# First head's queries placed by ScalarE, query products behind the second key score, variances' power ahead: a fused attention and feed-forward layer

## The chip, the cores and the metric

The kernel runs on one core of a Trainium2 chip. The metric is the device time of one execution in microseconds (us). The engines are TensorE (PE in the profile, its weight loads PEld), VectorE (DVE), ScalarE (ACT), GpSimd (POOL) and SyncE (SP, which here only issues transfers).

## The reference

The input x has 16 sequences of 512 tokens by 256 features, all float32. One layer adds to x an attention and a feed-forward part, both of the normalized x:

```
xn = (x - mean) / sqrt(var + 1e-5)
q = xn @ Wq.T                    # 8 heads of 64
latent = xn @ Wkv_down.T         # 64 wide
k, v = latent @ Wk_up.T, latent @ Wv_up.T
attn = softmax(q @ k.T / 8) @ v, all heads joined, @ Wo.T
fq(a) = a in blocks of 16 along the last axis, each scaled by max|a| / 6 and rounded to an FP4 grid
h = silu(fq(xn) @ fq(w_gate).T) * (fq(xn) @ fq(w_up).T)       # 704 wide
out = x + attn + fq(h) @ fq(w_down).T
```

## The kernel before

The weights are folded first: the query and key projections into one matrix per head that leads to the 64-wide latent space, the value and output projections into one matrix per head. Then the work is a software pipeline of 128 slots, one for each pair of a sequence and a head, and six slots for the tail. Slot t does these things, each for another piece of work: the exponentials and key scores of head t; the maximum scores of head t + 2 (a row maximum is taken ahead of the exponential); the gate and up projections of half a chunk of 128 tokens; the feed-forward block's quantization; in every even slot the weighting of a pair of heads (`po`), the denominators' product and their reciprocal, and the statistics and normalization of a chunk; in every odd slot the queries of a pair of heads, the down projection of a chunk, and the turning of a chunk. Slots 2 and 3 of eight add the output projection, slots 4 and 6 the latents of the next sequence.

Each engine's order is written out by hand in a function `slot(t)`, and the engines meet through semaphores. An engine executes its instructions in this order, so an instruction that waits holds all that stand behind it. The products of precise operands are computed in three parts (high times high, high times low, low times high): `limbs`, line 1082. So most tiles have a rounded high part, written by ScalarE, and a low part, the difference, written by VectorE.

The path of a pair of queries in an odd slot is this. TensorE's `queries` writes 128 rows (two heads of 64) to the bank `m1`. ScalarE's `queries_high` copies it to `qp_hi` (L696). VectorE's `queries_low` writes `qp_lo` (L927). SyncE's `place_query` (L414, L416) moves each head by transfers: `q_hi` of a head holds the same 64 rows twice, in rows 0 to 63 and 64 to 127, so two transfers for it, and one for `q_lo`. The first head of the pair is used by the maximum scores (`query_scores`, L1230) at the start of the next slot, the second one slot later. A maximum score goes to one of two banks `mx`, so each waits until VectorE has taken the row maximum (L838) of the score two before it. The gate projection (`into_hidden`) stands behind maximum scores 0 and 1 in TensorE's order.

ScalarE's order in an odd slot ends with exp 0 (L721), `queries_high`, exp 1, exp 2, exp 3 and the turned chunk's high part. VectorE's order in an odd slot has row maxima 0 and 1, the hidden block's products and scales, `queries_low`, the down projection's sum (L979), row maxima 2 and 3, and the scaling of the weighted pair (L990). In an even slot the reciprocal (L972) stands in place of the queries' low part, and the chunk's normalization `xn` (L900) and scales follow row maxima 2 and 3.

GpSimd sums a head's four exponentials in `key_sum` (L571, three additions; the last of a head in the next slot), splits the scaled pair (`on_lo`, L581), rounds the hidden block (L588, L590, L496) and, every second slot, takes the power -1/2 of a chunk's variances (`chunk_rstd`, L550), which the normalization needs, and multiplies the normalized chunk by its scales' inverse (`x_norm`, L496). Semaphore waits that matter here:

```
pe.wait_ge(mx_taken, u.n(CH, qc - 1))
pe.wait_ge(q_hi_placed[u.c % 2], m.n(2 * 16, 2 * 16))
dve.wait_ge(rstd_step, n.n(1, 1))
pool.wait_ge(x_scales, n.n(SCALE_STEPS, SCALE_STEPS))
```

They are, in this order: a maximum score waits for the row maximum of the score two before it; score 0 for the head's queries to be placed; the chunk's normalization for the power; the chunk's ratio for the chunk's scales.

Of the kernel before, what the change touches and what calls it, by code (L numbers as in the profile page):

```python
# [21 lines left out]
ACT = mybir.ActivationFunctionType  # L22
AX = mybir.AxisListType
F32 = mybir.dt.float32
# [48 lines left out]
def transformer_layer(nc, x, Wq, Wkv_down, Wk_up, Wv_up, Wo, w_gate, w_up, w_down, out):  # L73
# [18 lines left out]
    with ExitStack() as ctx:  # L92
# [3 lines left out]
        def sem(name):  # L96
            return ctx.enter_context(nc.semaphore(name))
# [130 lines left out]
        q_psum = sem("q_psum")  # L228
        q_hi_done = sem("q_hi_done")
        q_lo_done = sem("q_lo_done")  # L230
        q_hi_placed = [sem(f"q_hi_placed{b}") for b in range(2)]
        q_lo_placed = [sem(f"q_lo_placed{b}") for b in range(2)]
        mx_psum = sem("mx_psum")
        mx_taken = sem("mx_taken")
# [69 lines left out]
        def split_pair(t):  # L304

            return weighed_pair(t.plus(-2))
# [65 lines left out]
        def _(sp):  # L372
# [34 lines left out]
            def place_query(m, u):  # L407

                h = 2 * m.c % QH + u
                sp.wait_ge(q_hi_done, m.n(1, 1))  # L410
                if u and m.over(2).any():
                    sp.wait_ge(st_psum, m.n(2 * CH, -2 * CH))
                for v in range(2):
                    sp.dma_start(q_hi[v * R:(v + 1) * R, h, :].bitcast(F32), qp_hi[u * R:(u + 1) * R, :].bitcast(F32)).then_inc(q_hi_placed[u], 16)  # L414
                sp.wait_ge(q_lo_done, m.n(1, 1))
                sp.dma_start(q_lo[0:R, h, :].bitcast(F32), qp_lo[u * R:(u + 1) * R, :].bitcast(F32)).then_inc(q_lo_placed[u], 16)  # L416

# [65 lines left out]
        def _(pool):  # L483
# [63 lines left out]
            def chunk_rstd(n):  # L547

                pool.wait_ge(stats_step, n.n(4, 4))
                pool.tensor_tensor(rstd[:, n.c % 2, 1:2], rstd[:, n.c % 2, 0:1], minus_half[:, 0:1],  # L550
                                   ALU.pow).then_inc(rstd_step, 1)
# [21 lines left out]
            def slot(t):  # L573
                w = t.plus(-1)
                if w.within(SLOTS):
                    add_keys(w, 3)
                m = split_pair(t)
                if m is not None:

                    pool.wait_ge(on_hi_done, m.n(1, 1))  # L580
                    pool.tensor_tensor(on_lo[:, m.c % PAIRS, :], on[:, :], on_hi[:, m.c % PAIRS, :].bitcast(F32),  # L581
                                       ALU.subtract).then_inc(on_lo_done, 1)
                if w.within(SLOTS):

                    pool.wait_ge(h_magic_done, w.n(1, 1))
                    if w.any(1, -1):
                        pool.wait_ge(ht_psum, w.n(1, -1))
                    pool.tensor_tensor(h_norm[:, :], h_norm[:, :], h_magic[:, :], ALU.add).then_inc(h_round, 1)  # L588
                    pool.wait_ge(h_round, w.n(1, 1))
                    pool.tensor_tensor(h_norm[:, :], h_norm[:, :], h_magic[:, :], ALU.subtract).then_inc(h_grid, 1)  # L590
                    pool.wait_ge(h_grid, w.n(1, 1))
                    times_blocks(hq[:, w.c % 2, 0:HALF], h_norm[:, :], h_small[:, w.c % 2, 1, :]).then_inc(hq_done, 1)
                n = norm_chunk(w)
                if n is not None:
                    chunk_quant(n)
                n = norm_chunk(t)
                if n is not None:
                    chunk_rstd(n)
                if t.within(SLOTS):

                    if t.any():
                        pool.wait_ge(hq_done, t.n())
                    pool.wait_ge(h_scales, t.n(SCALE_STEPS, SCALE_STEPS))
                    times_blocks(h_norm[:, :], hid[:, t.c % 2, :], h_small[:, t.c % 2, 3, :]).then_inc(h_norm_done, 1)
                if n is not None:
                    chunk_ratio(n)
                if t.within(SLOTS):
                    add_keys(t, 1)
                    add_keys(t, 2)
# [34 lines left out]
        def _(act):  # L644
# [44 lines left out]
            def queries_high(m):  # L689

                act.wait_ge(q_psum, m.n(1, 1))

                if m.any():
                    for u in range(2):
                        act.wait_ge(q_hi_placed[u], m.n(2 * 16))
                act.activation(qp_hi[:, :], m1[:, :], ACT.Copy).then_inc(q_hi_done, 1)  # L696

            def tokens_part(s, bank):
# [13 lines left out]
            def slot(t):  # L712
                def exp(kc):
                    if t.within(SLOTS):
                        act.wait_ge(st_psum, t.n(CH, kc + 1))

                        if t.over(2).any(CH, kc + 1 - CH):
                            act.wait_ge(pv_done, t.over(2).n(CH, kc + 1 - CH))
                        if kc == 0 and t.any(CH - 1, 1 - CH):
                            act.wait_ge(sum_step, t.n(CH - 1, 1 - CH))  # L720
                        act.activation(probs[:, t.c % 2, kc, :], st[kc % 2][:, :], ACT.Exp).then_inc(exp_done, 1)  # L721

                if t.within(SLOTS):

                    act.wait_ge(gate_psum, t.n(1, 1))

                    if t.any(1, -1):
                        act.wait_ge(h_norm_done, t.n(1, -1))
                    act.activation(hid[:, t.c % 2, :], m1[:, 0:HALF], ACT.Tanh, scale=0.5).then_inc(tanh_done, 1)  # L729
                u = t.plus(1)  # L730
                if u.within(SLOTS):
                    negate(u)
                u = t.plus(-2)
                if u.within(SLOTS):
                    act.wait_ge(ht_psum, u.n(1, 1))
                    act.activation(ht_hi[:, u.c % 4, :, :], m2[:, 0:NB * P].rearrange("p (k q) -> p k q", k=NB),
                                   ACT.Copy).then_inc(ht_hi_done, 1)
                w = t.plus(-1)
                if w.within(SLOTS):
                    act.wait_ge(h_norm_done, w.n(1, 1))  # L740
                    act.activation(hid[:, w.c % 2, :], h_norm[:, :], ACT.Square, scale=MAGIC_SQUARE).then_inc(h_square, 1)
                    act.wait_ge(h_square, w.n(1, 1))
                    act.activation(h_magic[:, :], hid[:, w.c % 2, :], ACT.Copy, bias=MAGIC_LEAST).then_inc(h_magic_done, 1)  # L743
                n = norm_chunk(w)
                if n is not None:
                    chunk_magic(n)
                m = split_pair(t)
                if m is not None:

                    act.wait_ge(on_done, m.n(1, 1))  # L750

                    if m.over(PAIRS).any(2):
                        act.wait_ge(wov_psum, m.over(PAIRS).n(2))
                    act.activation(on_hi[:, m.c % PAIRS, :], on[:, :], ACT.Copy).then_inc(on_hi_done, 1)  # L754
                exp(0)
                m = q_pair(t)
                if m is not None:
                    queries_high(m)
                exp(1)
                exp(2)  # L760
                exp(3)
                s = lat_seq(t)
                if s is not None:
                    latents_high(s, m0)
                n = next_chunk(t)
                if n is not None:
                    turned_high(n, m2)
                s = ltok_seq(t)
                if s is not None:
                    tokens_part(s, m0)  # L770
# [306 lines left out]
        def _(pe):  # L1077
# [141 lines left out]
            def query_scores(t, qc):  # L1219

                u = t.plus(2)
                if u.within(SLOTS):
                    s, m = u.over(H), u.over(2)
                    if qc == 0:
                        pe.wait_ge(q_hi_placed[u.c % 2], m.n(2 * 16, 2 * 16))
                        pe.wait_ge(lat_hi_done, s.n(2, 2))
                        pe.wait_ge(lat_lo_done, s.n(1, 1))
                    if u.any(CH, qc - 1):
                        pe.wait_ge(mx_taken, u.n(CH, qc - 1))
                    pe.matmul(mx[qc % 2][:, :], q_hi[:, u.c % QH, qc * P:(qc + 1) * P], lat[:, s.c % 2, :],  # L1230
                              start=True, stop=True).then_inc(mx_psum, 1)
# [80 lines left out]
            def slot(t):  # L1312
# [5 lines left out]
                weigh(t)  # L1318
                weights_sum(t)
                key_scores(t, 0)  # L1320
                if q_pair(t) is not None:

                    if t.within(SLOTS):
                        pe.wait_ge(silu_done, t.n(1, 1))
                    else:
                        m1_free(t.plus(-1))
                        m1_free(t.plus(-2))
                m = q_pair(t)
                if m is not None:
                    queries(m)  # L1330
                key_scores(t, 1)
                d = down_chunk(t)
                if d is not None:

# [121 lines left out]
```

## Time and profile before

| | |
|---|---|
| time, median of 3 runs | 1445.34 us (1444.95 to 1447.39) |
| the profiled execution's time | 1445.94 us |
| its span, first to last instruction | 1444.1 us |
| TensorE busy | 1375.4 us (95%) |
| GpSimd busy | 1205.8 us (83%) |
| VectorE busy | 1188.5 us (82%) |
| ScalarE busy | 710.0 us (49%) |
| TensorE's granted clock, mean | 0.987 of 2.4 GHz |

Matmuls are pipelined, so a busy TensorE is not one at its peak. In the rows below, times are us from the span's start, or durations. "x16" is a count of instructions merged in one row. A bracket at a row's end is the idle time of the engine before it and what ended it.

### The profile page before, as it was taken

Reading aid. Unit: us, or ns where it says so; the run is one execution under the profiler, and the core shown is the slowest. Engines: PE = TensorE matmul, PEld = TensorE weight load, DVE = VectorE, ACT = ScalarE, POOL = GpSimd, SP = SyncE. Lnnn points to the kernel's source line nnn. Section 1 sums busy time; section 2 is a strip of 40 time slices with the busy share of each in tenths; the row PEclk is TensorE's granted clock in tenths of the full one; section 3 lists DMA queues with packets and bytes.
Section 4 is the critical chain, followed back from the end, with each engine's and each line's share of the span. In section 5 each row is a group of like instructions: output and inputs, shape, how many; then the busy total and the mean of one; then the engine's idle time right before and its main releaser. Section 6 shows DMA issues by size and latency. Waiting matters only on the chain.

```text
span 1444.1 us, 25366 instructions
## 1 busy us (share of the span) xinstructions
PE 1375.4 (95%) x7908; PEld 1024.4 (71%) x7908; DVE 1188.5 (82%) x2415; ACT 710.0 (49%) x1549; POOL 1205.8 (83%) x1302
## 2 busy tenths in 40 slices
PE   3689999999999999999999999999999999999996
PEld 3457677777777777776867777686777777677775
DVE  8878888887888888788888888879788888977662
ACT  4545445454545545454454544545455454545441
POOL 6788888888888889889888888988888888877773
PEclk8799999999999999999999999999999999999998
DMA  4222132122223222212322222222321321222120
GB/s 129 56 66 70 45 86 73 55 74 77 63 60 88 69 58 74 78 50 73 85 57 74 74 63 63 74 69 59 87 67 48 85 74 55 65 70 63 49 60 30
DMA packets 73572, 98.06 MB, mean 68 GB/s; under 512 B 12768, under 2 KB 40160, under 8 KB 73440
## 3 DMA queue, kind: packets, MB, share of 16 engines
q1 hardware_dynamic: 73440, 96.45, 24.9%
q8 instruction: 65, 1.06, 0.3%
q14 instruction: 67, 0.55, 0.1%
HBM read 37.16 MB, written 8.65 MB: 32 GB/s over the span
## 4 chain that ended last, share of the span: by engine, by line
PE 54%; POOL 28%; DVE 9%; issue 5%; ACT 1%; DMA 1%; SPq 1%; POOLq 0%; DVEq 0%; ACTq 0%
PE m L1082 26%; POOL key_sum L571 13%; PE po L1294 8%; PE mx L1230 5%; PE st L1259 5%; PE st L1260 4%; POOL h_norm L590 2%; POOL h_norm L588 2%; POOL hq L496 2%; PE m L1308 2%; DVE inv_den L972 2%; PE m L1244 2%; POOL h_norm L496 2%; DVE xn L900 1%; DVE row_max L838 1%
## 5 line engine op out<-in xcount | busy, mean ns | idle before, releaser
L721 ACT ACTIVATE probs<-st 128x512 f32<-128x512 f32 x512 | 284.3, 594 | 311.6 <-PE st L1260 311.6
L571 POOL TENSOR_TENSOR key_sum<-key_sum,probs 128x512 f32<-128x512 f32 x256 | 329.1, 1286 | 36.7
L838 DVE TENSOR_REDUCE row_max<-mx 128x1 f32<-128x512 f32 x512 | 322.6, 671 | 0.7 <-PE mx L1230 0.2
L1294 PE MATMUL po<-probs,lat_tok 128*64 128x512 f32 x1024 | 233.8, 598 | 0.0
L1259 PE MATMUL st<-q_hi,lat 128*128 128x512 f32 x512 | 217.3, 424 | 0.7 <-ACT probs L721 0.5
L1260 PE MATMUL st<-q_lo,lat 65*128 65x512 f32 x512 | 203.1, 397 | 0.0
L1230 PE MATMUL mx<-lat,q_hi 128*128 128x512 f32 x512 | 176.3, 420 | 12.8 <-DVE row_max L838 4.6
L1082 PE MATMUL m<-wgu_hi,xt_hi 128*128 128x352 f32 x512 | 168.3, 329 | 5.6 <-DVE lat_tok L933 2.9
L1082 PE MATMUL m<-wgu_hi,xt_lo 128*128 128x352 f32 x512 | 165.6, 323 | 0.0
L1082 PE MATMUL m<-wgu_lo,xt_hi 128*128 128x352 f32 x512 | 165.6, 323 | 0.0
L571 POOL TENSOR_TENSOR key_sum<-probs 128x512 f32<-128x512 f32 x128 | 164.3, 1284 | 0.0
L729 ACT ACTIVATE hid<-m 128x352 f32<-128x352 f32 x128 | 59.5, 465 | 210.3 <-PE m L1082 210.3
L1294 PEld LDWEIGHTS po<-probs,lat_tok 128*64 128x64 f32 x1024 | 67.8, 136 | 123.9 <-issue 123.9
L1259 PEld LDWEIGHTS st<-q_hi,lat 128*128 128x128 f32 x512 | 96.3, 188 | 64.8 <-ACT probs L721 26.2
L972 DVE RECIPROCAL inv_den<-m 128x256 f32<-128x256 f32 x64 | 111.6, 1744 | 36.1 <-PE m L1308 36.1
L581 POOL TENSOR_TENSOR on_lo<-on,on_hi 128x512 fp32r<-128x512 f32 x64 | 81.7, 1277 | 55.2 <-ACT on_hi L754 55.1
L1230 PEld LDWEIGHTS mx<-lat,q_hi 128*128 128x128 f32 x512 | 88.8, 191 | 44.3 <-issue 11.9
L588 POOL TENSOR_TENSOR h_norm<-h_norm,h_magic 128x352 f32<-128x352 f32 x128 | 111.3, 869 | 9.5 <-ACT h_magic L743 9.5
L590 POOL TENSOR_TENSOR h_norm<-h_norm,h_magic 128x352 f32<-128x352 f32 x128 | 109.9, 859 | 10.0
L1082 PE MATMUL m<-wd_hi,ht_hi 128*128 128x256 f32 x384 | 109.5, 285 | 0.8 <-DVE acc L1006 0.8
L1082 PE MATMUL m<-wd_hi,ht_lo 128*128 128x256 f32 x384 | 109.4, 285 | 0.0
L1082 PE MATMUL m<-wd_lo,ht_hi 128*128 128x256 f32 x384 | 109.3, 285 | 0.0
(178 smaller groups left out, 3310.6 us busy)
## 6 DMA issues: line engine op xcount, KB each, us to landing
q_hi<-qp_hi SPq DMA_DIRECT2D x256, 128.0 KB, 2.3
q_lo<-qp_lo SPq DMA_DIRECT2D x128, 128.0 KB, 2.4
inv_b<-inv_rows SPq DMA_DIRECT2D x128, 128.0 KB, 2.8
x_in<-in_L_attn_x_dram SPq DMA_DIRECT2D x64, 128.0 KB, 2.3
acc<-in_L_attn_x_dram SPq DMA_DIRECT2D x64, 128.0 KB, 2.1
out_dram<-acc SPq DMA_DIRECT2D x32, 256.0 KB, 2.6
q_lo<-neg_max SPq DMA_DIRECT2D x128, 2.0 KB
inv_rows<-inv_den SPq DMA_DIRECT2D x64, 4.0 KB
```

What stands on the lines that cost most here:

```text
L571: pool.tensor_tensor(total, first, last, ALU.add).then_inc(sum_step, 1)
L581: pool.tensor_tensor(on_lo[:, m.c % PAIRS, :], on[:, :], on_hi[:, m.c % PAIRS, :].bitcast(F32), ALU.subtract).then_inc(on_lo_done, 1)
L588: pool.tensor_tensor(h_norm[:, :], h_norm[:, :], h_magic[:, :], ALU.add).then_inc(h_round, 1)
L590: pool.tensor_tensor(h_norm[:, :], h_norm[:, :], h_magic[:, :], ALU.subtract).then_inc(h_grid, 1)
L721: act.activation(probs[:, t.c % 2, kc, :], st[kc % 2][:, :], ACT.Exp).then_inc(exp_done, 1)
L838: dve.tensor_reduce(row_max[:, u.c % 2, qc:qc + 1], mx[qc % 2][:, :], AX.X, ALU.max).then_inc(mx_taken, 1)
L972: dve.reciprocal(inv_den[:, m.c % 2, :], m2[:, 0:T // 2]).then_inc(inv_done, 1)
L1082: last = pe.matmul(dst, a, b, start=(n == 0), stop=(n == len(ms) - 1))
L1230: pe.matmul(mx[qc % 2][:, :], q_hi[:, u.c % QH, qc * P:(qc + 1) * P], lat[:, s.c % 2, :], start=True, stop=True).then_inc(mx_psum, 1)
L1259: pe.matmul(st[kc % 2][:, :], lat[:, s.c % 2, keys], q_hi[:, h, :], start=True, stop=False)
L1260: pe.matmul(st[kc % 2][:, :], lat1[:, s.c % 2, keys], q_lo[:, h, :], start=False, stop=True).then_inc(st_psum, 1)
L1294: last = pe.matmul(po[v * R:(v + 1) * R, :], lat_tok[:, s.c % 2, kc, 0:R], probs[:, v, kc, :], start=(kc == 0), stop=(kc == CH - 1))
```

## The change

Three edits. First, the first head of each pair of queries is placed by ScalarE: two copies of 64 rows from the bank `m1`, one to rows 0 to 63 and one to rows 64 to 127 of `q_hi`, ahead of the copy to `qp_hi`; its two transfers are gone, the second head's remain. Second, the query products move behind the second key score in TensorE's order, and `queries_high` behind exp 1 in ScalarE's. Third, GpSimd's power of the variances moves from behind the rounding of the hidden block to directly behind the last key sum.

```diff
 place_query (SyncE)
-                for v in range(2):
-                    sp.dma_start(q_hi[v * R:(v + 1) * R, h, :].bitcast(F32), qp_hi[u * R:(u + 1) * R, :].bitcast(F32)).then_inc(q_hi_placed[u], 16)
+                if u:
+                    for v in range(2):
+                        sp.dma_start(q_hi[v * R:(v + 1) * R, h, :].bitcast(F32), qp_hi[R:P, :].bitcast(F32)).then_inc(q_hi_placed, 16)
 slot (GpSimd)
                 if w.within(SLOTS):
                     add_keys(w, 3)
+                n = norm_chunk(t)
+                if n is not None:
+                    chunk_rstd(n)
                 m = split_pair(t)
...
                 n = norm_chunk(t)
-                if n is not None:
-                    chunk_rstd(n)
 queries_high (ScalarE)
                 act.wait_ge(q_psum, m.n(1, 1))
+                h = 2 * m.c % QH
+                if m.over(2).any():
+                    act.wait_ge(st_psum, m.n(2 * CH, -3 * CH))
+                for v in range(2):
+                    act.activation(q_hi[v * R:(v + 1) * R, h, :], m1[0:R, :], ACT.Copy).then_inc(q_hi_first, 1)
                 if m.any():
-                    for u in range(2):
-                        act.wait_ge(q_hi_placed[u], m.n(2 * 16))
+                    act.wait_ge(q_hi_placed, m.n(2 * 16))
                 act.activation(qp_hi[:, :], m1[:, :], ACT.Copy).then_inc(q_hi_done, 1)
 slot (ScalarE)
                 exp(0)
+                exp(1)
                 m = q_pair(t)
                 if m is not None:
                     queries_high(m)
-                exp(1)
                 exp(2)
 query_scores (TensorE)
-                        pe.wait_ge(q_hi_placed[u.c % 2], m.n(2 * 16, 2 * 16))
+                        if u.c % 2:
+                            pe.wait_ge(q_hi_placed, m.n(2 * 16, 2 * 16))
+                        else:
+                            pe.wait_ge(q_hi_first, m.n(2, 2))
 slot (TensorE)
                 key_scores(t, 0)
+                key_scores(t, 1)
                 if q_pair(t) is not None:
...
                     queries(m)
-                key_scores(t, 1)
```

## Rows read from the trace of the kernel before

**Rows 1.** The profile's page, part 4: shares of the chain by engine.

```profile
PE 54%; POOL 28%; DVE 9%; issue 5%; ACT 1%; DMA 1%; SPq 1%; POOLq 0%; DVEq 0%; ACTq 0%
```

**Rows 2.** The chain, 718 to 806 us: start, length, what.

```profile
726.35 1.60 DVE inv_den L972
...
764.43 1.28 POOL key_sum L571
...
765.85 0.64 PE m L1308 x8
...
804.33 0.64 PE mx L1230 x2
```

**Rows 3.** Waits over the span: who for whom, us in total, times, longest.

```profile
POOL x_norm L496 <- DVE x_small L826: 71.6, 57, 1.7
...
DVE qp_lo L927 <- ACT qp_hi L696: 37.3, 44, 1.6
...
PEld mx L1230 <- DMA q_hi<-qp_hi: 10.2, 28, 1.5
...
DVE xn L900 <- POOL rstd L550: 9.4, 14, 0.7
...
PE mx L1230 <- DMA q_hi<-qp_hi: 3.5, 4, 1.2
```

**Rows 4.** ScalarE's timeline, end of slot 68 and slot 69: start, duration, what.

```profile
794.90 0.60 ACT L686 ACTIVATE lat<-m 128x512 fp32r<-128x512 f32 x1 [0.77 <-PE m L1082]
795.40 0.58 ACT L687 ACTIVATE lat<-m 64x512 fp32r<-64x512 f32 x1
...
800.27 0.58 ACT L721 ACTIVATE probs<-st 128x512 f32<-128x512 f32 x1
800.74 0.59 ACT L696 ACTIVATE qp_hi<-m 128x512 fp32r<-128x512 f32 x1
801.22 0.60 ACT L721 ACTIVATE probs<-st 128x512 f32<-128x512 f32 x1
803.45 1.09 ACT L721 ACTIVATE probs<-st 128x512 f32<-128x512 f32 x2 [1.63 <-PE st L1260]
```

**Rows 5.** VectorE's timeline, slot 69.

```profile
801.37 0.69 DVE L927 TENSOR_TENSOR qp_lo<-m,qp_hi 128x512 fp32r<-128x512 f32 x1 [0.92 <-ACT qp_hi L696]
802.59 0.42 DVE L979 TENSOR_TENSOR acc<-m,acc 128x256 f32<-128x256 f32 x1 [0.53 <-PE m L1082]
802.93 1.28 DVE L838 TENSOR_REDUCE row_max<-mx 128x1 f32<-128x512 f32 x2
```

**Rows 6.** TensorE's timeline, starts of slots 70 and 73, denominators of 74.

```profile
804.24 0.73 PE L1230 MATMUL mx<-lat,q_hi 128*128 128x512 f32 x2
804.81 0.32 PE L1082 MATMUL m<-wgu_hi,xt_hi 128*128 128x352 f32 x1
...
834.19 1.00 PE L1230 MATMUL mx<-lat,q_hi 128*128 128x512 f32 x2 [0.19 <-DVE row_max L838]
835.03 0.32 PE L1082 MATMUL m<-wgu_hi,xt_hi 128*128 128x352 f32 x1
...
851.10 0.64 PE L1308 MATMUL m<-key_sum,ones 128*32 128x256 f32 x8 [0.41 <-POOL key_sum L571]
```

**Rows 7.** VectorE's timeline, end of slot 72.

```profile
833.42 1.22 DVE L838 TENSOR_REDUCE row_max<-mx 128x1 f32<-128x512 f32 x2
834.71 0.87 DVE L900 TENSOR_SCALAR xn<-x_in,mean_var,rstd 128x256 f32<-128x256 f32 x1
```

**Rows 8.** GpSimd's timeline, slot 72.

```profile
834.12 0.55 POOL L550 TENSOR_TENSOR rstd<-rstd,minus_half 128x1 f32<-128x1 f32 x1
834.64 0.79 POOL L496 TENSOR_TENSOR h_norm<-hid,h_small 128x352 f32<-128x352 f32 x1
836.67 0.62 POOL L496 TENSOR_TENSOR x_norm<-xn,x_small 128x256 f32<-128x256 f32 x1 [1.25 <-DVE x_small L826]
```

**Rows 9.** VectorE's timeline, start of the program.

```profile
44.66 0.69 DVE L927 TENSOR_TENSOR qp_lo<-m,qp_hi 128x512 fp32r<-128x512 f32 x1 [1.59 <-ACT qp_hi L696]
```

More of the change, by code:

```diff
@@ L230, in transformer_layer @@
         q_lo_done = sem("q_lo_done")
-        q_hi_placed = [sem(f"q_hi_placed{b}") for b in range(2)]
+        q_hi_placed = sem("q_hi_placed")
+        q_hi_first = sem("q_hi_first")
         q_lo_placed = [sem(f"q_lo_placed{b}") for b in range(2)]
```

## Prediction

> **What bounds the kernel now.** The profile's page comes first. Its chain of what ended last is 54% TensorE and 28% GpSimd [rows 1], so no single engine sets the pace throughout, and an average over the span would mislead. The next view is the chain in order of time over one sequence, eight slots of the pipeline or some 85 us (from the denominators' product at 765.85 [rows 2] to the same product of the next sequence at 851.10 [rows 6]). The reader is to see a change of owner [rows 2]. From the denominators of slot 62 the path goes through VectorE's reciprocal into GpSimd, whose sums and products run one after the other until 765.85, where TensorE waits for the last key sum. From there to the end of the window the path is TensorE alone, which hardly stops. So each sequence has a GpSimd-paced half (slots 6, 7, 0, 1 of eight, slot 62 being a slot 6) and a TensorE-paced half (2 to 5). A microsecond lost by TensorE in its half costs a microsecond; in the other half there is some cover. The table of waits then says what there is to win, and the timelines of one odd slot (69) and one even slot (72) say in what order things come.
>
> **What the change takes away.** TensorE's first maximum score of an even slot waits for the transfer of the first head's queries: 28 and 4 waits, 13.7 us in all, the longest 1.5 us [rows 3]. That is the ceiling, 0.95% of the time; the transfers are gone from SyncE's queue too (128 of 256), but nothing on the path waits for that queue otherwise. VectorE waits 9.4 us for the power of the variances, 14 times [rows 3]; GpSimd 71.6 us for the chunk's scales, 57 times, about 1.25 us each [rows 3].
>
> **What it adds, ScalarE.** In an odd slot ScalarE now does exp 0, exp 1, two 64-row copies, the 128-row high part qp_hi, then exp 2 and 3. In slot 69 exp 0 starts at 800.27, qp_hi at 800.74, exp 1 at 801.22 [rows 4]: one step is 0.48 us. The copies are new, and nothing in the trace writes rows 0 to 63 to other rows; the nearest rows are the latents' two copies, 128 and then 64 rows of 512, 0.60 and 0.58 us long and 0.50 us apart [rows 4]. Half the rows cost the same, so I take 0.50 each. From below: half of a step, 0.24, if rows counted; from above, 0.60, the whole duration with no overlap. Then exp 1 starts at 800.74, the copies at 801.22 and 801.72, and qp_hi at 802.22: 1.48 us later (0.96 to 1.68). The first head's queries are in place at about 802.3, far ahead of 804.24, when the maximum scores start [rows 6]: that wait goes. Exp 2 starts at 803.45 after a long idle time [rows 4], so ScalarE still reaches it in time. TensorE's queries end later only by the key score put ahead of them, and before ScalarE gets to them.
>
> **Who waits for the later qp_hi.** VectorE, in its program's order. The low part qp_lo stands behind qp_hi and ahead of the down projection's sum and the row maxima 2 and 3 of the slot. In slot 69 qp_lo starts at 801.37 after an idle time of 0.92 us; the down sum at 802.59 after 0.53 us of idle time for TensorE; the two maxima at 802.93, for 1.28 us [rows 5]. With qp_lo at 802.85 its 0.69 us end at 803.54; with the usual 0.08 us of overlap the down sum starts at 803.46, 0.87 later: the 0.53 us of cover is used up. The maxima then run from 803.80 to 805.08. The next slot's maximum scores reuse their two banks: score 0 waits for maximum 2, score 1 for maximum 3, and the gate projection stands behind both. Slot 73 shows what that looks like: maxima from 833.42 for 1.22 us, so to 834.64 [rows 7], and the gate at 835.03 [rows 6], 0.39 us after. So the gate of slot 70 starts at about 805.47, against 804.81 now, when it waits for the transfer [rows 6]. The transfer's wait is replaced by a longer one for the maxima: **0.65 us lost per such boundary**. With copies of 0.24 us it is still 0.14; with 0.60 it is 0.86.
>
> **How often it counts.** Four odd slots in eight. Slot 3 is followed by the output projection, 24 matmuls, and has cover. Slot 5 (here 69) ends in the TensorE half, and its 0.65 counts in full. Slots 7 and 1 lie in the GpSimd half: TensorE waits there at the end (0.41 us at 851.10 [rows 6]), and the second key score, now ahead of the queries, covers some of their wait for VectorE. I count these two at nothing beyond the shift they inherit; bounds 0 and 0.25 us per sequence, since two losses of 0.65 can exceed that cover. Some 15 sequences have slot 5 in the steady part: 15 x 0.65 = 9.8 us.
>
> **The power.** GpSimd's work is the same; the power only moves ahead. In slot 72 it starts at 834.12, the product behind it at 834.64; VectorE's normalization starts at 834.71, takes 0.87 us, and the chunk's ratio follows at 836.67 after 1.25 us idle [rows 7, 8]. The normalization needs both the power and the maxima, which end at 834.64. Moved ahead, the power (0.55) pushes the product before it to the same 834.7, so the product behind starts when it did. VectorE reaches the normalization when its maxima are done, by then later than 834.7: I take no gain. Bound: see the first rival.
>
> **The rest.** At the start VectorE idles 1.59 us for the first qp_hi [rows 9]; two copies ahead of it add up to 1.0 us to a path that runs through it; I take 0.7. The few long waits for a transfer, which slots outside the pattern have, are won back: I take 1.5 us (0 to 7, what 13.7 leaves when 32 common waits of 0.2 go off).
>
> **Sum.** 9.8 + 0.7 - 1.5 = 9.0 us on the profiled execution's 1445.94, 1454.9; that execution lies 0.6 above the median of the runs, so 1454.3. I forecast 1454.
>
> **Rivals.**
> *Faster: the early power lets VectorE in ahead of GpSimd's product.* The normalization of slot 72 lasts 0.87 us and ends 0.15 us after the product that started just before it [rows 7, 8]: it seems to wait for the whole product. Today it can never start ahead of that product, as the power it needs comes directly before. If it does, it runs about 0.4 us alone, the scales follow, and GpSimd's 1.25 us shrink by 0.3 to 0.6. Two even slots of the GpSimd half give 0.6 to 1.2 us a sequence; above 0.65 it outweighs the boundary. At 0.9 the sum on the median is 1445.3 - 15 x 0.25 + 0.7 - 1.5 = 1441; at 1.2, 1436. Against it: it decides at 834.7, with the maxima's end at 834.64, and any lateness of TensorE loses it.
> The Trainium skill (SBUF — State Buffer, "SBUF: two separate sides") says that VectorE and GpSimd share a port pair, which whichever instruction starts first holds to its end. The normalization's end 0.15 us behind the product agrees. With VectorE first by that rule the sum would be this rival's 1441; with the order of the rows, GpSimd first, it stays at 1454.
> *No change:* copies near 0.24 us, or the two effects even: 1443 to 1448.
> *Slower still:* boundaries 7 and 1 cost their 0.25 too: 15 x 0.25 more, 1458. Speaks for it that both run through the same queue of ScalarE and VectorE.
> *It does not do what it says:* the transfer's wait was small anyway, so that this alone gives no more than 3 us; it is inside the first two.
>
> **Chances.** Forecast 0.57, slower still 0.12, no change 0.13, faster rival 0.18. Range: 1440 (part of the faster rival) to 1459. The forecast's own range is 1449 to 1458 (0.35 to 0.8 us per boundary). A measurement of this kernel tells about 0.2%, 2.9 us, from no change: slower 0.69, same 0.13, faster 0.18.
>
> **What would show it.** Right: waits of the maximum scores for a transfer nearly gone, those for row maxima grown to 0.4 to 0.8 us at slots 0, 2 and 6 of eight; VectorE's wait for qp_hi from 37.3 to some 100 us; its wait for TensorE before the down sum nearly gone; the copies 0.5 us apart. Wrong: gates of slot 6 no later after the queries than now; GpSimd's 71.6 us clearly shrunk; copies well under 0.5 us.

## The result: 1.7% slower, three times the forecast loss

The changed kernel takes 1470.15 us (median of 4 runs, 1469.48 to 1470.53) against 1445.27 us for the kernel before beside it (4 runs, 1444.95 to 1447.39). The ratio is 1.0168, with a 95% interval of 1.0151 to 1.0186. The direction was forecast. The size was not: 24.9 us were lost where 8.7 were expected, and the time lies outside the range. The profiled execution took 1470.34 us, its span is 1468.5 us, and TensorE's mean granted clock is 0.986, as good as before's 0.987.

In the lines of the changed kernel the code has moved a little: exp is L728, the placements L700, the copy to `qp_hi` L703, `qp_lo` L934, the down sum L986, the row maxima L845, the maximum scores L1240, the products of `limbs` L1089. First the chain's shares by engine, which answer to [rows 1]:

```profile
PE 67%; ACT 14%; DVE 10%; issue 6%; POOL 2%; DVEq 0%; DMA 0%; ACTq 0%; POOLq 0%; SPq 0%
```

GpSimd, which held 28%, holds 2%, and ScalarE has gone from 1% to 14%. So the GpSimd-paced half of the sequence is gone, and something new paces it. The chain in order of time (start, length, what), over the stretch that answers to [rows 2], says what:

```profile
729.49 0.47 ACT q_hi L700
...
729.98 0.59 ACT q_hi L700
...
730.60 0.61 ACT qp_hi L703
...
731.23 0.04 DVE qp_lo L934
...
731.84 0.41 DVE acc L986
732.25 0.61 DVE row_max L845
...
733.00 0.47 PE mx L1240
...
752.87 0.61 DVE row_max L845
...
753.61 0.47 PE mx L1240
...
773.09 0.61 DVE row_max L845
...
773.83 0.47 PE mx L1240
```

The path runs from ScalarE's two placements and `qp_hi` through VectorE's low part, down sum and row maximum back to TensorE's maximum score. It does so at 733.00, the boundary after slot 61 (a slot 5 of eight), and again at 753.61 and 773.83, after slots 7 and 1 of eight, the two that the prediction counted at nothing. The waits (who for whom, us in total, times, longest) answer to [rows 3]:

```profile
DVE qp_lo L934 <- ACT qp_hi L703: 145.2, 63, 3.2
...
POOL x_norm L498 <- DVE x_small L833: 73.5, 57, 2.5
...
PE mx L1240 <- DVE row_max L845: 25.9, 48, 1.9
...
PEld mx L1240 <- DVE row_max L845: 24.4, 69, 1.1
...
DVE acc L986 <- PE m L1089: 5.8, 4, 2.6
```

The maximum scores no longer wait for a transfer. They wait 50 us for row maxima (13.2 us before), and VectorE's wait for `qp_hi` has grown from 37.3 to 145.2 us. Slot 69 in detail, in the timelines of ScalarE, VectorE and TensorE (start, duration, what, and in brackets the idle time before), answering to [rows 4], [rows 5] and [rows 6]:

```profile
815.36 1.07 ACT L728 ACTIVATE probs<-st 128x512 f32<-128x512 f32 x2
816.31 1.20 ACT L700 ACTIVATE q_hi<-m 64x512 fp32r<-64x512 f32 x2
817.53 0.60 ACT L703 ACTIVATE qp_hi<-m 128x512 fp32r<-128x512 f32 x1
818.57 1.09 ACT L728 ACTIVATE probs<-st 128x512 f32<-128x512 f32 x2 [0.44 <-PE st L1270]
```

```profile
818.16 0.69 DVE L934 TENSOR_TENSOR qp_lo<-m,qp_hi 128x512 fp32r<-128x512 f32 x1 [2.72 <-ACT qp_hi L703]
818.77 0.41 DVE L986 TENSOR_TENSOR acc<-m,acc 128x256 f32<-128x256 f32 x1
819.10 1.28 DVE L845 TENSOR_REDUCE row_max<-mx 128x1 f32<-128x512 f32 x2
```

```profile
819.93 1.00 PE L1240 MATMUL mx<-lat,q_hi 128*128 128x512 f32 x2 [0.49 <-DVE row_max L845]
820.77 0.32 PE L1089 MATMUL m<-wgu_hi,xt_hi 128*128 128x352 f32 x1
```

From exp 0 to `qp_hi` it is 817.53 - 815.36 = 2.17 us, against 0.47 before: 1.70 later. The down sum's idle time of 0.53 us is used up, the maxima end at 820.38, and the gate starts 0.39 later.

To see where the loss falls, take the start of each slot's gate (the first product behind the slot's maximum score 1 in TensorE's timeline) and the step from it to the next slot's gate. The table holds medians over eleven sequences in the steady part, in us; the last column is the median period of eight slots. The last five rows belong to the experiments.

| kernel | 0 | 1 | 2 | 3 | 4 | 5 | 6 | 7 | period |
|---|---|---|---|---|---|---|---|---|---|
| before | 10.33 | 9.54 | 12.91 | 12.07 | 10.90 | 9.67 | 10.03 | 9.88 | 85.30 |
| after | 10.04 | 10.18 | 12.43 | 12.17 | 10.91 | 10.52 | 10.03 | 10.54 | 86.90 |
| order_only | 10.03 | 9.84 | 12.45 | 12.11 | 10.90 | 10.16 | 10.04 | 10.28 | 85.79 |
| place_only | 10.04 | 9.70 | 12.67 | 12.08 | 10.90 | 10.05 | 10.03 | 10.14 | 85.68 |
| power_only | 10.02 | 9.34 | 12.78 | 12.07 | 10.90 | 9.65 | 10.03 | 9.93 | 84.73 |
| low_behind_maxima | 10.14 | 9.38 | 12.61 | 12.11 | 10.90 | 9.73 | 10.13 | 9.77 | 84.77 |
| late_power | 10.03 | 9.38 | 12.93 | 12.07 | 10.90 | 9.51 | 10.03 | 9.88 | 84.73 |

After against before: slot 5 loses 0.85, slot 7 loses 0.66, slot 1 loses 0.64; slot 2 gives back 0.48 and slot 0 gives back 0.29. The period grows by 1.60. By absolute gate times the loss is 0.5 us at slot 2 of the program, 3.4 at slot 5, 5.5 at slot 16, and 19.0 more by slot 112, twelve sequences later (1.58 each); after that nothing is added.

### The profile page after: what moved, and what is told of

The parts are those of the page before. It is cut to its first block, busy times and chain, and to the rows that moved or that the text cites. A ratio compares the mean times of both kernels' runs of the same rounds, so it can differ in the third digit from the quotient of the medians.

```text
span 1468.5 us, 25429 instructions
## 1 busy us (share of the span) xinstructions
PE 1390.1 (95%) x7908; PEld 1028.0 (70%) x7908; DVE 1147.6 (78%) x2415; ACT 783.6 (53%) x1677; POOL 1209.4 (82%) x1302
## 4 chain that ended last, share of the span: by engine, by line
PE 67%; ACT 14%; DVE 10%; issue 6%; POOL 2%; DVEq 0%; DMA 0%; ACTq 0%; POOLq 0%; SPq 0%
PE m L1089 28%; PE po L1304 15%; PE mx L1240 8%; PE st L1269 5%; PE st L1270 4%; ACT q_hi L700 3%; DVE row_max L845 3%; PE m L1254 3%; PE m L1318 2%; ACT probs L728 2%; ACT qp_hi L703 2%; ACT h_magic L750 2%; DVE inv_den L979 2%; ACT hid L748 1%; ACT ht_hi L743 1%
## 5 line engine op out<-in xcount | busy, mean ns | idle before, releaser
L728 ACT ACTIVATE probs<-st 128x512 f32<-128x512 f32 x512 | 277.0, 593 | 228.1 <-PE st L1270 228.1
L845 DVE TENSOR_REDUCE row_max<-mx 128x1 f32<-128x512 f32 x512 | 322.5, 671 | 0.7
L1240 PE MATMUL mx<-lat,q_hi 128*128 128x512 f32 x512 | 186.9, 426 | 32.9 <-DVE row_max L845 25.9
L1089 PE MATMUL m<-wgu_hi,xt_hi 128*128 128x352 f32 x512 | 169.2, 330 | 2.2
L1089 PE MATMUL m<-wgu_lo,xt_hi 128*128 128x352 f32 x512 | 166.5, 325 | 0.0
L1089 PE MATMUL m<-wgu_hi,xt_lo 128*128 128x352 f32 x512 | 166.4, 325 | 0.0
L934 DVE TENSOR_TENSOR qp_lo<-m,qp_hi 128x512 fp32r<-128x512 f32 x64 | 44.3, 692 | 145.2 <-ACT qp_hi L703 145.2
L1240 PEld LDWEIGHTS mx<-lat,q_hi 128*128 128x128 f32 x512 | 90.8, 190 | 80.7 <-issue 43.3
L1089 PE MATMUL m<-wd_hi,ht_hi 128*128 128x256 f32 x384 | 109.3, 285 | 0.8 <-DVE acc L1013 0.8
L1089 PE MATMUL m<-wd_lo,ht_hi 128*128 128x256 f32 x384 | 109.3, 285 | 0.0
```

The costliest lines, as they stand in the source:

```text
L845: dve.tensor_reduce(row_max[:, u.c % 2, qc:qc + 1], mx[qc % 2][:, :], AX.X, ALU.max).then_inc(mx_taken, 1)
L1089: last = pe.matmul(dst, a, b, start=(n == 0), stop=(n == len(ms) - 1))
```

## The experiments

**The three edits alone.** power_only makes the third edit alone:

```diff
 slot (GpSimd)
+                n = norm_chunk(t)
+                if n is not None:
+                    chunk_rstd(n)
                 m = split_pair(t)
```

> The kernel before with the third edit alone (the power directly behind the last key sum). Queue theory (the whole loss is qp_hi late in ScalarE's queue, carried by VectorE's order to the row maxima): no loss, 1441 to 1448 us, VectorE's 9.4 us of waiting for the power gone, GpSimd's 71.6 us of waiting for the chunk's scales little changed. Power theory (the early power holds up GpSimd's split and rounding, and so the rest): a part of the 24.9 us, over 1450 us.

Measured: 1438.10 us, ratio 0.9936 (0.9923 to 0.9948). The edit that I had counted at nothing is a gain of 0.64%, more than either theory allowed. The wait of GpSimd for the chunk's scales falls from 71.6 us to this:

```profile
POOL x_norm L496 <- DVE x_small L827: 53.7, 57, 1.7
```

The slot that answers to [rows 7] and [rows 8] shows how, first in GpSimd's timeline, then in VectorE's:

```profile
829.12 0.79 POOL L496 TENSOR_TENSOR hq<-h_norm,h_small 128x352 f32<-128x352 f32 x1
829.98 0.79 POOL L496 TENSOR_TENSOR h_norm<-hid,h_small 128x352 f32<-128x352 f32 x1
831.23 0.62 POOL L496 TENSOR_TENSOR x_norm<-xn,x_small 128x256 f32<-128x256 f32 x1 [0.46 <-DVE x_small L827]
```

```profile
829.50 0.55 DVE L901 TENSOR_SCALAR xn<-x_in,mean_var,rstd 128x256 f32<-128x256 f32 x1
```

Before, the normalization ends 0.15 us behind the product `h_norm` that was running when it began (835.58 against 835.43). Here it begins one product earlier, under `hq`, and ends 0.14 behind that one (830.05 against 829.91), so GpSimd waits 0.46 us where it waited 1.25. That is the faster rival's mechanism in part: VectorE gets in ahead of the product that held it before, but is often held by the one before that. Over the whole trace, 56 of 64 normalizations of the kernel before begin under `h_norm`; here 14 do, 28 begin under `hq`, and 19 under no GpSimd instruction (0.40 us each, as the median). The Trainium skill (SBUF — State Buffer, "SBUF: two separate sides") says that VectorE and GpSimd share one pair of ports, which a VectorE instruction in a two-port mode (or one with two inputs in SBUF) and a GpSimd instruction lock against each other: whichever started first holds it until it ends. These traces agree: an end 0.14 to 0.15 us behind GpSimd's in 54 of the 56 in the kernel before, and in 41 of the 42 here. The other three began in the product's last 0.10 to 0.22 us and took their 0.40.

order_only makes the second edit alone, with all transfers kept:

```diff
 slot (ScalarE)
                 exp(0)
+                exp(1)
...
                     queries_high(m)
-                exp(1)
 slot (TensorE)
                 key_scores(t, 0)
+                key_scores(t, 1)
...
                     queries(m)
-                key_scores(t, 1)
```

> The kernel before with the second edit alone: the query products behind the second key score, qp_hi behind exp 1, all transfers kept. Queue theory: qp_hi starts 0.48 us later, which the 0.53 us of cover ahead of the down sum takes up, but the first head's transfers start 0.48 us later as well, so the maximum scores wait longer for them at slots 0, 2 and 6 of eight: 1448 to 1458 us, waits for row maxima not grown. Order theory (the moved key score itself loses time on TensorE): most of the loss, over 1462 us.

Measured: 1456.72 us, ratio 1.0063 (1.0049 to 1.0077). `qp_hi` starts 0.96 us behind exp 0, 0.49 later than before, and everything behind it is late, the transfers first. Its waits:

```profile
PEld mx L1230 <- DMA q_hi<-qp_hi: 35.8, 47, 2.5
...
PE mx L1230 <- DMA q_hi<-qp_hi: 23.8, 45, 2.2
```

13.7 us of waits for the transfer became 59.6. So the first edit has to make up for the second.

place_only makes the first edit alone, with `queries_high` still behind exp 0:

```diff
 queries_high (ScalarE)
                 act.wait_ge(q_psum, m.n(1, 1))
+                for v in range(2):
+                    act.activation(q_hi[v * R:(v + 1) * R, h, :], m1[0:R, :], ACT.Copy).then_inc(q_hi_first, 1)
...
                 act.activation(qp_hi[:, :], m1[:, :], ACT.Copy).then_inc(q_hi_done, 1)
```

> The kernel before with the first edit alone: two placements ahead of qp_hi, exp 1 still behind it. Queue theory: qp_hi 1.2 us later, the down sum 0.6 to 0.7 us later, each of the boundaries 6, 0 and 2 of eight 0.4 us longer than before: 1452 to 1463 us. Power and order theories: no loss, 1440 to 1448 us, as the transfer's wait is gone.

Measured: 1451.48 us, ratio 1.0026 (1.0017 to 1.0035): a loss of 3.9 us against 1447.63 for the kernel before beside it, where 7 to 18 were expected. Slot 5 grows by the expected 0.4, but slots 7 and 1 by 0.42 together, and slots 2 and 0 give back 0.53. ScalarE's timeline in slot 69:

```profile
803.58 0.58 ACT L727 ACTIVATE probs<-st 128x512 f32<-128x512 f32 x1
804.06 1.19 ACT L699 ACTIVATE q_hi<-m 64x512 fp32r<-64x512 f32 x2
805.27 0.60 ACT L702 ACTIVATE qp_hi<-m 128x512 fp32r<-128x512 f32 x1
```

The placements make `qp_hi` 1.22 us later (1.69 against 0.47), and slot 5 grows by 0.38. In the changed kernel the lateness is 0.48 more (1.70) and slot 5 grows by 0.85, 0.47 more: once the cover is gone, each tenth of lateness costs a tenth.

The three ratios add to +0.25%; together the edits give +1.68%. Without the power, the other two add to +0.89%. order_place, the changed kernel without the early power, says how the power enters:

```diff
 slot (GpSimd)
-                n = norm_chunk(t)
-                if n is not None:
-                    chunk_rstd(n)
                 m = split_pair(t)
...
                 n = norm_chunk(t)
+                if n is not None:
+                    chunk_rstd(n)
```

> The changed kernel without its third edit (the power where it was). Theory that TensorE's path through qp_hi and the row maxima now sets the pace in both halves: GpSimd has slack, and the early power gains nothing there, so the time stays within 3 us of the changed kernel's, 1467 to 1475 us. Theory that the early power still gives its 9 us: 1478 us or more. Theory that the power works against the other two edits: under 1465 us.

Measured: 1472.30 us, ratio 1.0175 (1.0161 to 1.0188), period 86.92: not to be told from the changed kernel, and nearly twice the 0.89%, which fits a cover that each edit alone could draw on and that only counts once. The power's 0.64% is worth nothing behind the late queries, since GpSimd sets no pace there.

**Which order carries the lateness.** low_behind_maxima is the changed kernel with VectorE's low part moved behind the slot's row maxima 2 and 3:

```diff
 slot (VectorE)
-                m = q_pair(t)
-                if m is not None:
-                    queries_low(m)
...
                 max_rows(t, 3)
+                m = q_pair(t)
+                if m is not None:
+                    queries_low(m)
```

> The changed kernel with one line of VectorE's order moved: the queries' low part behind the slot's last two row maxima instead of ahead of the down sum. ScalarE's queue and its late qp_hi stay. Theory that VectorE's order carries the lateness to TensorE: the row maxima come on time, only the gate's wait for the low part stays, and 12 to 30 us come back: 1440 to 1458 us. Theory that ScalarE's work itself, or late exps, costs: 1465 to 1475 us.

Measured: 1439.60 us, ratio 0.9948 (0.9933 to 0.9963). ScalarE still does everything late, and 30 us come back. VectorE's timeline in slot 69, and the waits:

```profile
799.02 0.42 DVE L983 TENSOR_TENSOR acc<-m,acc 128x256 f32<-128x256 f32 x1 [2.21 <-PE m L1089]
799.36 1.28 DVE L845 TENSOR_REDUCE row_max<-mx 128x1 f32<-128x512 f32 x2
800.56 0.68 DVE L934 TENSOR_TENSOR qp_lo<-m,qp_hi 128x512 fp32r<-128x512 f32 x1
```

```profile
POOL x_norm L498 <- DVE x_small L833: 53.7, 57, 1.7
PEld m L1089 <- DVE qp_lo L934: 20.6, 47, 1.1
PEld mx L1240 <- DVE row_max L845: 9.5, 25, 1.1
```

The down sum waits for TensorE again and the maxima follow at once. The waits for row maxima are back near the before's, and GpSimd's wait is power_only's 53.7: the early power pays as soon as TensorE is on time. `qp_lo` now holds up a weight load instead (20.6 us), and slots 3 and 5 keep 0.04 and 0.06 of their loss.

**Placing without lateness.** place_late leaves the kernel before in order, with `qp_hi` behind exp 0, and has ScalarE fill the first head's `q_hi` behind exp 1, from `qp_hi`, in place of the two transfers:

```diff
 slot (ScalarE)
                     queries_high(m)
                 exp(1)
+                if m is not None:
+                    queries_first(m)
 queries_first (ScalarE), new
+                for v in range(2):
+                    act.activation(q_hi[v * R:(v + 1) * R, h, :], qp_hi[0:R, :].bitcast(F32), ACT.Copy).then_inc(q_hi_first, 1)
```

> The first edit alone, but qp_hi keeps its place behind exp 0, and the two placements come behind exp 1, copied from qp_hi, in the 1.6 us in which ScalarE idles before exp 2. Queue theory: qp_hi and VectorE's order as before, the wait for the transfer gone: no loss, 1436 to 1445 us, and waits of the maximum scores for row maxima no larger than before. A theory in which the placements themselves cost (more work on ScalarE, exps late): over 1450 us.

Measured: 1446.49 us, ratio 0.9993 (0.9984 to 1.0002): no difference, and not the gain that was expected. The waits for the transfer are gone and slot 5 is 0.20 shorter, but the chain's shares show who takes that back:

```profile
PE 51%; POOL 31%; DVE 9%; issue 6%; ACT 1%; POOLq 0%; DMA 0%; SPq 0%; DVEq 0%; ACTq 0%
```

GpSimd, 28% before, has 31%: its half starts sooner and ends when it did. Slot 0 grows from 10.33 to 10.54.

late_power adds the early power to place_late (the diff of power_only).

> The placements behind exp 1, copied from qp_hi, and the early power; the order of key score and queries as before. Theory that the late placement shortens TensorE's half and the power GpSimd's, and that each was held back by the other half: both add up, 1428 to 1437 us. Theory that the placement gives nothing: as with the power alone, 1437 to 1441 us.

Measured: 1436.83 us, ratio 0.9932 (0.9919 to 0.9944). Its median is the lowest of the study, and it beats the kernel before and the changed one, but its gain is power_only's within the intervals: the placement adds nothing that can be told from none. Its period is the same 84.73: the 0.14 us that the placement wins in slot 5 are lost in slot 2 (12.93 against 12.78), where TensorE's denominators wait for GpSimd's key sum (5.1 us in all in power_only):

```profile
PE m L1326 <- POOL key_sum L573: 9.2, 17, 1.9
```

late_power_keys adds to it the second key score ahead of the queries in TensorE's order alone.

> As late_power, and on TensorE alone the second key score ahead of the query products (ScalarE's order stays exp 0, qp_hi, exp 1). Theory that this covers the queries' wait for VectorE (7.5 us in all before) and that the queries still end before ScalarE comes to them: 0 to 6 us under late_power. Theory that the later queries make qp_hi late: above late_power.

Measured: 1437.32 us, ratio 0.9933 (0.9920 to 0.9945). Slot 1 falls to 9.15 and slot 2 grows to 13.13: again given back to GpSimd, as the denominators' wait for the key sum grows to 11.8 us.

**Why the placements don't overlap.** waits_first is the changed kernel with ScalarE's wait for the second head's transfers put ahead of the placements, so that no wait stands between the second placement and `qp_hi`:

```diff
 queries_high (ScalarE)
-                for v in range(2):
-                    act.activation(q_hi[v * R:(v + 1) * R, h, :], m1[0:R, :], ACT.Copy).then_inc(q_hi_first, 1)
                 if m.any():
                     act.wait_ge(q_hi_placed, m.n(2 * 16))
+                for v in range(2):
+                    act.activation(q_hi[v * R:(v + 1) * R, h, :], m1[0:R, :], ACT.Copy).then_inc(q_hi_first, 1)
                 act.activation(qp_hi[:, :], m1[:, :], ACT.Copy).then_inc(q_hi_done, 1)
```

> The changed kernel with ScalarE's wait for the second head's transfers put ahead of the two placements instead of between them and qp_hi. Theory that a wait between two instructions of ScalarE keeps them from overlapping (the step from the second placement to qp_hi is 0.62 us, not 0.50): qp_hi 0.1 us earlier, three boundaries a sequence, 3 to 6 us less than the changed kernel, 1464 to 1467 us. Theory that a placement of 64 rows across partitions does not overlap what follows, wait or not: as the changed kernel, 1468 to 1472 us, step still 0.6.

Measured: 1468.44 us, ratio 1.0145 (1.0132 to 1.0158). The interval overlaps the changed kernel's, so the time decides nothing; the chain's rows do (start, length, what):

```profile
814.46 0.47 ACT q_hi L702
...
814.96 0.59 ACT q_hi L702
...
815.58 0.61 ACT qp_hi L703
```

From the second placement to `qp_hi` it is still 0.62 us. The wait is not the reason.

**Filling GpSimd's wait.** power_ratio is power_only with the first key sum of an even slot put ahead of the chunk's ratio, so that GpSimd sums where it would wait:

```diff
 slot (GpSimd)
+                if t.within(SLOTS):
+                    add_keys(t, 1)
...
-                    add_keys(t, 1)
```

> The kernel before with the early power, and GpSimd's first key sum of an even slot ahead of the chunk's ratio, so that it fills the time in which GpSimd waits for the chunk's scales (53.7 us in all with the early power). Theory that GpSimd still sets the pace of its half: 1424 to 1435 us, this wait under 20 us. Theory that TensorE's own path sets it now: as the power alone, 1436 to 1440 us.

Measured: 1459.08 us, ratio 1.0074 (1.0060 to 1.0088): a miss. The instructions of one tile, `xn` (duration in ns, least, median, most), first in power_only, then in power_ratio:

```profile
L901 DVE TENSOR_SCALAR xn<-x_in,mean_var,rstd x60: 403/578/956, 38.8 to 1253.1; 128x256 f32<-128x256 f32 x60
```

```profile
L902 DVE TENSOR_SCALAR xn<-x_in,mean_var,rstd x60: 402/1317/1537, 38.8 to 1276.1; 128x256 f32<-128x256 f32 x60
```

The normalization's median is 1.32 us where it was 0.58. Of 64, 19 begin under the 1.29 us key sum that now runs there and end 0.15 behind it. Another 17 begin 0.05 to 0.10 us ahead of that key sum, in the last moments of the product before it, and also end 0.15 behind it. One of these, with GpSimd's next instructions:

```profile
842.08 1.49 DVE L902 TENSOR_SCALAR xn<-x_in,mean_var,rstd 128x256 f32<-128x256 f32 x1
```

```profile
842.13 1.28 POOL L571 TENSOR_TENSOR key_sum<-probs 128x512 f32<-128x512 f32 x1
844.66 0.62 POOL L496 TENSOR_TENSOR x_norm<-xn,x_small 128x256 f32<-128x256 f32 x1 [1.25 <-DVE x_small L828]
```

The seven that begin 0.11 to 0.16 us ahead of the key sum run their 0.40 us. By the recorded starts, then, the rule quoted above does not hold in those 17 cases: VectorE started first and was held all the same. Here it needs a lead of some 0.1 us. Held, VectorE delivers the scales late, so GpSimd's wait comes back behind the key sum: 54.1 us in all, not under 20. VectorE's share of the chain goes from 10 to 17%, and TensorE's waits for `lat_tok`, which VectorE writes behind the normalization, grow from 12.7 to 33.1 us. Two more kernels add this edit to late_power: late_power_ratio alone, and late_power_ratio_tok with VectorE's sum of the latents' tokens moved ahead of the normalization too.

> late_power with the same move of the first key sum. Theory that the late placement gained nothing because GpSimd's half took it back at the denominators of slot 2: with GpSimd's wait filled, the transfer's wait gone shows now, 2 to 6 us under power_ratio. Theory that the placement gives nothing: equal to power_ratio within 1.5 us.

> late_power_ratio, and VectorE's sum of the turned latents ahead of the chunk's normalization instead of behind it, as TensorE waits 0.6 us for it once a sequence. Theory that TensorE's path sets the pace there: 3 to 9 us under late_power_ratio. Theory that the normalization then comes late and holds up GpSimd: no less.

Measured: 1441.47 us, ratio 0.9958 (0.9946 to 0.9970), and 1446.86 us, ratio 0.9996 (0.9987 to 1.0004). Both lose against late_power, though GpSimd's wait for the scales falls from 53.5 to 37.7 and 48.7 us. The first was expected 2 to 6 us under power_ratio and lies 17.6 under. The number of normalizations that the key sum holds goes with the time: 15 of 64 at 1441.47, 29 at 1446.86, 36 at 1459.08 in power_ratio. The wait was not idle time to be filled for nothing: it kept VectorE's normalization free of GpSimd. How much of each loss is that hold-up was not separated.

## Why the prediction missed

The mechanism was right: a later `qp_hi` holds up VectorE's queue, the next slot's maximum scores wait for row maxima, and the loss of TensorE's half counts in full. Also right were the gate 0.39 us behind the maxima, the transfer's waits gone, and the down sum's wait nearly gone (46.3 us in 64 waits, now 5.8 in 4). These missed:

- **Slots 7 and 1.** The step that failed most is "I count these two at nothing beyond the shift they inherit; bounds 0 and 0.25 us per sequence". They cost 0.66 and 0.64, and 0.48 and 0.29 come back in slots 2 and 0. The rows held a better price: TensorE's spare time there was 0.41 us [rows 6], once a sequence, and two losses of 0.65 were set against it. That leaves 0.89, not 0.25. Put into the sum, 15 x (0.65 + 0.89) + 0.7 - 1.5 = 22.3, and 1445.94 + 22.3 - 0.6 = 1467.6. That this comes near 1470.15 is in part luck: by the table 0.77 came back, not 0.41, so the two cost 0.53 net, and the terms below make up for it. The rival "slower still" named the place and was mis-sized by the same bound. That the cover is limited, whatever is lost, is seen in the steps: slot 2 gives back 0.46 in order_only, where slots 7 and 1 lose 0.70 together, and 0.48 in the changed kernel, where they lose 1.30.
- **The boundary's 0.65.** It measured 0.85. Copies "0.50 each", 0.50 apart, were taken from the latents' pair; they start 0.61 apart, with no overlap, so `qp_hi` was 1.70 late, not 1.48, just past the upper bound of 1.68. That bound's own price was 0.86.
- **The power.** "I take no gain" is right for the changed kernel (order_place) but its reason is not: alone, the edit is worth 0.64%, and the normalization does get in one product sooner. With the late queries GpSimd is off the path, and the gain has nowhere to go. In the table the late queries and the early power both shorten slots 0 and 2, by 0.29 and 0.48 and by 0.31 and 0.13: they draw on the same time of GpSimd's half, so the effects don't add.
- **The start.** The 0.7 us fits the first boundary alone (0.5 at slot 2). By slot 5 it is 3.4: at the starts of slots 2 and 4 TensorE waits 1.94 us for row maxima, where it waited 1.24 for the transfer. So the loss builds up in the first slots too, and 1.6 us a sequence follow.

The term for the long waits, 1.5 us, was not measured by itself. The forecast's own range was also added up too wide: 0.35 to 0.8 us per boundary, by its terms, give 1449.8 to 1456.5, not 1449 to 1458.

## What to carry to other kernels

When a copy is put ahead of another, follow each in-order queue behind it until something has spare time, and charge all losses of a period against that spare time once, not each loss against all of it. If a late producer has to stay, move its consumer behind what the bottleneck waits for: one place in VectorE's order was worth 30 us here. An edit that gains in one half of a period is worth nothing while another edit has moved the pace out of that half, so time the edits apart.

## What the hardware showed that was not expected

Two 64-row copies from a bank, one to the same rows and one 64 rows further, take 1.20 us, and the next copy starts 0.61 to 0.62 us behind the second one's start, while exps next to them, 0.58 to 0.60 long, start 0.48 apart. The Trainium skill (ScalarE: Activation LUTs, "What ACT_TABLE_LOAD costs") says that ACTIVATEs back to back overlap by about 93 ns; the trace agrees for exps, which overlap by 0.10 to 0.11, and not for these copies. The copies from `qp_hi` in place_late (1.28 us for two) don't overlap either, so it is not the bank. Nor is it the 64 rows: the first placement, to its own rows, starts 0.48 behind exp 1, and the latents' 64-row copy, also to its own rows, is overlapped by the copy behind it in the one place of the kernel before where one follows at once:

```profile
37.83 0.58 ACT L687 ACTIVATE lat<-m 64x512 fp32r<-64x512 f32 x1
38.30 0.58 ACT L649 ACTIVATE wgu_hi<-st 128x512 fp32r<-128x512 f32 x1
```

What does not overlap is the shifted copy, with the one before it and the one behind it. That the shift is the cause fits all these rows; a pair of copies without a shift was not run.

A VectorE normalization that begins under a GpSimd instruction with more than some 0.3 us left ends about 0.15 us behind it, whether that runs 0.79 us (a product) or 1.29 (a key sum); one that begins up to 0.10 us ahead of a key sum is held by it as well. A busier GpSimd can thus cost VectorE more than it saves: from power_only to power_ratio the normalization's median goes from 0.58 to 1.32 us and the time up by 1.4%, of which the hold-up's share was not separated.
